# Token statistics computed for all tiles at once, y transposed before the last sums, and fused operations in the normalisations

## What was changed

- `norm` (used in `back` and `tail`) takes the mean and the subtraction in one operation, and the division by D and the addition of eps in another: five operations and the inverse root in place of seven and the root.
- The statistics of `front` (mean, variance and both inverse roots) leave `front`. `token_stats` computes them before the loop, first for tiles 0 and 1, then for the 14 others, 4 tiles in each wide operation. The second call is woven into `elu(0)`, 4 of its operations after each of `elu`'s.
- `front` keeps a subtraction, two multiplications and the addition to `h_all`.
- TensorE transposes y (`y_turned`), and ScalarE copies it (`y_taken`), in step 7 of the recurrence, after the sums over `zprod` and before those over `prod`; before, both came after the recurrence.

```diff
-NORM = 7 + RSQRT
+NORM = 5 + RSQRT
...
+        mean_all = sb("mean_all", [P, NT * ROWS])
+        scale_all = sb("scale_all", [P, 2, NT * ROWS])
+        var_all, x_all, t_all = [lg[:, i].rearrange("p b e -> p (b e)") for i in range(3)]
...
-                a.did(V.tensor_scalar(st[:, 1], st[:, 0], 1.0 / D, None, ALU.mult))
-                yield
-                a.settle()
-                a.did(V.tensor_tensor(cen[:], src, over_d(st[:, 1]), ALU.subtract))
+                a.did(V.scalar_tensor_tensor(out=cen[:], in0=over_d(st[:, 0]), scalar=-1.0 / D, in1=src, op0=ALU.mult,
+                                             op1=ALU.add))
...
-                a.did(V.tensor_scalar(st[:, 2], st[:, 0], 1.0 / D, None, ALU.mult))
-                yield
-                a.settle()
-                a.did(V.tensor_scalar(st[:, 1], st[:, 2], EPS, None, ALU.add))
+                a.did(V.tensor_scalar(st[:, 1], st[:, 0], 1.0 / D, EPS, ALU.mult, ALU.add))
...
+            def token_stats(name, lo, hi):
+
+                a = stage(name, 0)
+                for at in range(lo, hi, STAT_TILES):
+                    n = min(STAT_TILES, hi - at) * ROWS
+                    src = h_all[:, at:at + n // ROWS].rearrange("p t b d -> p (t b) d")
+                    some = slice(at * ROWS, at * ROWS + n)
+                    centred = zprod[:].rearrange("p h s d -> p (h s d)")[:, 0:n * D].rearrange("p (b d) -> p b d", d=D)
+                    a.did(V.tensor_reduce(mean_all[:, some], src, AX, ALU.add))
+                    yield
+                    a.settle()
+                    a.did(V.tensor_scalar(mean_all[:, some], mean_all[:, some], 1.0 / D, None, ALU.mult))
+                    yield
+                    a.settle()
+                    a.did(V.tensor_tensor(centred, src, mean_all[:, some].unsqueeze(2).broadcast_to([P, n, D]), ALU.subtract))
+                    yield
+                    a.settle()
+                    a.did(V.tensor_tensor(centred, centred, centred, ALU.mult))
+                    yield
+                    a.settle()
+                    a.did(V.tensor_reduce(var_all[:, some], centred, AX, ALU.add))
+                    yield
+                    a.settle()
...
+                yield from rsqrt(a, one, x, t)
...
+                yield from rsqrt(a, two, x, t)
+                a.close()
+
             def front(t):
+
                 a = stage("front", t)
-                yield from norm(a, of_tile(t))
-                a.did(V.tensor_tensor(sqr[:], cen[:], over_d(st[:, 3]), ALU.mult))
-
-                a.did(V.tensor_tensor(st[:, 4], st[:, 2], st[:, 3], ALU.mult))
...
-                yield from rsqrt(a, st[:, 5], st[:, 1], st[:, 0])
+                def of(y):
+                    return over_d(y[:, bass.ds(t * ROWS, ROWS)])
+                a.did(V.tensor_tensor(cen[:], of_tile(t), of(mean_all), ALU.subtract))
+                yield
+                a.settle()
+                a.did(V.tensor_tensor(sqr[:], cen[:], of(scale_all[:, 0]), ALU.mult))
+                yield
+                a.settle()
 
                 if not is_first(t):
                     dve.wait_ge(ring_full, fill(t - 2, "oT") + 1)
-                a.did(V.tensor_tensor(onorm[:], sqr[:], over_d(st[:, 5]), ALU.mult))
+                a.did(V.tensor_tensor(onorm[:], sqr[:], of(scale_all[:, 1]), ALU.mult))
+                yield
                 a.did(V.tensor_tensor(of_tile(t), of_tile(t), sqr[:], ALU.add))
                 a.close()
...
+            run(token_stats("stats0", 0, FIRST_STATS))
             run(front(0))
             run(front(1))
-            run(elu(0))
+            stats = token_stats("stats1", FIRST_STATS, NT)
+            weave(elu(0), stats, 4)
+            run(stats)
...
+                    if i == ROWS - 1 and not is_first(t):
+                        y_turned(t - 1)
                     for half in range(2):
                         pe.wait_ge(v_did[f"rec{half}"], t * STEPS[f"rec{half}"] + REC_P2(i))
                         summed(half, prod, i + 1, True).then_inc(h_summed[half], 1)
...
-                if not first:
-                    y_turned(t - 1)
...
+                    if i == ROWS - 1 and not first:
+                        y_taken(t - 1)
...
-                if not first:
-                    y_taken(t - 1)
```

More of the change, by code:

```diff
@@ L97, with stat_steps @@
         NT: ring_order(True, False, False)}
-STEPS = dict(setup=20 + RSQRT + ROWS + 8, encode=9 + RSQRT, front=NORM + 6 + RSQRT, mix=6, dots=2, elu=5, rkprep=2, rksum=4, rdots=15,
+STAT_TILES = 4
+FIRST_STATS = 2
+def stat_steps(tiles):
+    return 5 * -(-tiles // STAT_TILES) + 5 + 2 * RSQRT
+STEPS = dict(setup=20 + RSQRT + ROWS + 8, encode=9 + RSQRT, front=4, stats0=stat_steps(FIRST_STATS), stats1=stat_steps(NT - FIRST_STATS), mix=6, dots=2, elu=5, rkprep=2, rksum=4, rdots=15,
              back=NORM + 2, gates=19, init=2, delta=14, rdelta=13, rec0=74, rec1=74, tail=NORM + 5)
@@ L634, in _ @@
             dve.wait_ge(token_stored, NT)
+            def token_stats(name, lo, hi):
[20 more added lines that the diff above has]
+                    a.settle()
+                var, x, t = var_all[:, lo * ROWS:hi * ROWS], x_all[:, lo * ROWS:hi * ROWS], t_all[:, lo * ROWS:hi * ROWS]
+                one, two = scale_all[:, 0, lo * ROWS:hi * ROWS], scale_all[:, 1, lo * ROWS:hi * ROWS]
+                a.did(V.tensor_scalar(var, var, 1.0 / D, None, ALU.mult))
+                yield
+                a.settle()
+                a.did(V.tensor_scalar(x, var, EPS, None, ALU.add))
+                yield
+                a.settle()
+                yield from rsqrt(a, one, x, t)
+                a.did(V.tensor_tensor(var, var, one, ALU.mult))
+                yield
+                a.settle()
+                a.did(V.tensor_tensor(var, var, one, ALU.mult))
+                yield
+                a.settle()
+                a.did(V.tensor_scalar(x, var, EPS, None, ALU.add))
+                yield
+                a.settle()
+                yield from rsqrt(a, two, x, t)
+                a.close()
@@ L637, in front @@
             def front(t):
                 a = stage("front", t)
-                yield from norm(a, of_tile(t))
-                a.did(V.tensor_tensor(sqr[:], cen[:], over_d(st[:, 3]), ALU.mult))
-                a.did(V.tensor_tensor(st[:, 4], st[:, 2], st[:, 3], ALU.mult))
+                def of(y):
+                    return over_d(y[:, bass.ds(t * ROWS, ROWS)])
+                a.did(V.tensor_tensor(cen[:], of_tile(t), of(mean_all), ALU.subtract))
                 yield
                 a.settle()
-                a.did(V.tensor_tensor(st[:, 4], st[:, 4], st[:, 3], ALU.mult))
+                a.did(V.tensor_tensor(sqr[:], cen[:], of(scale_all[:, 0]), ALU.mult))
@@ L646, in front @@
                 yield
                 a.settle()
-                a.did(V.tensor_scalar(st[:, 1], st[:, 4], EPS, None, ALU.add))
-                yield
-                a.settle()
-                yield from rsqrt(a, st[:, 5], st[:, 1], st[:, 0])
                 if not is_first(t):
                     dve.wait_ge(ring_full, fill(t - 2, "oT") + 1)
-                a.did(V.tensor_tensor(onorm[:], sqr[:], over_d(st[:, 5]), ALU.mult))
+                a.did(V.tensor_tensor(onorm[:], sqr[:], of(scale_all[:, 1]), ALU.mult))
```

## What the kernel has to compute

```python
h = tok(x)                                  # token encoder: (8 rows, 2048 positions, D = 64)
h = h + attn(_layernorm(h), ...)            # attn normalises its input once more (layer_norm with lng, lnb),
                                            # projects to q, k, v, rk, rv, beta, rbeta, and runs a delta-rule scan and
                                            # a recurrent scan over the 8 rows; returns x + out
h = h + ffn(_layernorm(h), ...)             # 16 experts, top 2 by gate; y = x + moe, then a layer norm
...
def _layernorm(x, axis=-1, eps=1e-05):
    m = jnp.mean(x, axis=axis, keepdims=True)
    v = jnp.var(x, axis=axis, keepdims=True)
    return (x - m) / jnp.sqrt(v + eps)
```

## Where the time went without the edit

| what | value |
|---|---|
| median of 3 runs | 2781.18 us (2780.07 to 2790.58) |
| the profiled execution: its own time, its span | 2799.92 us, 2798.0 us |
| VectorE (DVE) busy | 2305.6 us, 82%, 5152 instructions |
| TensorE (PE) busy | 1962.4 us, 70% |
| ScalarE (ACT) busy | 900.4 us, 32% |
| GpSimd (POOL) busy | 377.7 us, 13% |
| mean granted clock of TensorE | 0.817 of full speed |
| chain that ended last | DVE 53%, PE 23%, issue 13%, ACT 6% |

### Profiler output for the unedited kernel

One profiled execution on the slowest core, in us unless ns is written; L12 is line 12 of the kernel. 1 busy time (PEld: TensorE's weight loads), 2 busy tenths in 40 slices (PEclk: granted clock), 3 DMA queues, 4 the chain that ended last, 5 costly groups with the idle time before them and its releaser, 6 DMA issues.

```text
span 2798.0 us, 42675 instructions
## 1 busy us (share of the span) xinstructions
PE 1962.4 (70%) x13746; PEld 1204.3 (43%) x13746; DVE 2305.6 (82%) x5152; ACT 900.4 (32%) x1920; POOL 377.7 (13%) x261
## 2 busy tenths in 40 slices
PE   1784376858685867768685858778686858686665
PEld 1452262626354443526263534536263534535251
DVE  0473889899898989888898989798888979798971
ACT  0343223333342323233333424232333324242212
POOL 0000002020120303020201102030202102030302
PEclk9895597979696988879697979688696969788787
DMA  3000002021111202020211111020201101020202
GB/s 74 0 0 8 8 16 61 16 54 28 32 39 28 51 16 64 19 61 21 54 28 32 40 35 44 15 64 19 61 21 47 35 25 44 14 65 17 65 1 69
DMA packets 101067, 97.36 MB, mean 35 GB/s; under 512 B 38878, under 2 KB 67839, under 8 KB 100609
## 3 DMA queue, kind: packets, MB, share of 16 engines
q1 hardware_dynamic: 100834, 94.33, 13.1%
HBM read 80.64 MB, written 13.63 MB: 34 GB/s over the span
## 4 chain that ended last, share of the span: by engine, by line
DVE 53%; PE 23%; issue 13%; ACT 6%; SPq 3%; DMA 1%; DVEq 0%; POOL 0%; ACTq 0%; POOLq 0%
PE h_ps L1223 6%; DVE prod L839 6%; DVE hs L755 6%; DVE zprod L819 5%; DVE rdots L759 5%; DVE qd L843 4%; DVE prod L858 4%; PE ring_ps L1096 3%; DVE hs L795 2%; SPq L383 2%; PE ring_ps L1128 2%; PE vec_ps L1195 2%; PE l_pair L1266 2%; PE y_ps L1280 1%; PE ring_ps L1183 1%
## 5 line engine op out<-in xcount | busy, mean ns | idle before, releaser
L487 POOL TENSOR_TENSOR gx<-xT,gb 128x512 f32<-128x512 f32 x256 | 377.0, 1475 | 2400.6 <-DMA gb<-g_rows 1798.2
L1223 PE MATMUL h_ps<-prod,ident 128*128 128x128 f32 x2304 | 323.5, 300 | 160.5 <-DVE prod L858 160.5
L1266 PE MATMUL l_pair<-gx,w 64*128 64x512 f32 x1024 | 325.9, 713 | 104.5 <-POOL gx L487 60.0
L1223 PEld LDWEIGHTS h_ps<-prod,ident 128*128 128x128 f32 x2304 | 300.5, 211 | 184.5 <-DVE prod L858 181.8
L1479 ACT ACTIVATE hT<-l_pair 128x1024 f32<-128x1024 f32 x256 | 263.3, 1028 | 301.7 <-PE l_pair L1266 301.6
L1223 PE MATMUL h_ps<-zprod,ident 128*128 128x128 f32 x2304 | 304.3, 288 | 29.6 <-DVE zprod L819 26.4
L1223 PEld LDWEIGHTS h_ps<-zprod,ident 128*128 128x128 f32 x2304 | 278.9, 199 | 85.2 <-issue 45.5
L1280 PE MATMUL y_ps<-hT,w 128*64 128x512 f32 x1024 | 290.8, 648 | 0.1
L839 DVE TENSOR_TENSOR prod<-rk,eh 128x384 f32<-128x384 f32 (+6 forms) x224 | 237.6, 1102 | 15.0 <-ACT eh L1521 13.4
L1096 PE MATMUL ring_ps<-slowT,oT 64*128 64x256 f32 (+1 forms) x768 | 203.6, 496 | 65.3 <-ACT v L1401 38.0
L1266 PEld LDWEIGHTS l_pair<-gx,w 64*128 64x128 f32 x1024 | 89.2, 204 | 267.8 <-issue 225.4
(11 more groups left out here) (194 smaller groups left out, 2946.6 us busy)
## 6 DMA issues: line engine op xcount, KB each, us to landing
gb<-g_rows SPq DMA_DIRECT2D x256, 256.0 KB, 3.9
gram_rows<-exT SPq DMA_DIRECT2D x512, 16.0 KB, 1.8
raw<-gram_rows SPq DMA_DIRECT2D x128, 64.0 KB, 2.3
out_h<-h_all SPq DMA_DIRECT2D x16, 256.0 KB, 2.8
kqT<-in_dft SPq DMA_DIRECT2D x1, 1536.0 KB
w<-in_L_ffn_w SPq DMA_DIRECT2D x3, 512.0 KB
g_rows<-gT SPq DMA_DIRECT2D x16, 64.0 KB, 1.5
prod<-in_phase SPq DMA_DIRECT2D x1, 873.0 KB
```

The costliest lines, as they stand in the source:

```text
L487: pool.tensor_tensor(gx[e % 2][:], xT[:], gb[slot][:, e % CHUNK, :], ALU.mult).then_inc(gx_ready, 1)
L1223: mm = T_.matmul(h_ps[half][:, 0:HH * DH], ident[:], src[:, half * HH:(half + 1) * HH, j, :], start=(j == 0 and not last), stop=(j == m - ...
L1266: mm = T_.matmul(l1_ps[a], w1[rows, e, :], gx[e % 2][rows, :], start=True, stop=True)
```

## On the chip

The edit saved 3.5% of the run time.

The changed kernel took 2686.31 us (median of 4 runs, 2682.69 to 2696.93) beside 2785.88 us for the kernel before: a ratio of 0.9648, 95% interval 0.9607 to 0.9688, about 99 us less. The profiled executions spanned 2688.0 us and 2798.0 us.

A forecast was written before the change was run, and what follows sets the result against it. VectorE, busy 82% of the span, was taken to bound most of each tile, TensorE's sums the turn and the recurrence's first steps. Sum: -22 - 2 - 45 + 14 = -55 us, giving 2726 us, range 2700 to 2757.

The forecast's parts named there:

- right side: Sign of the whole forecast: faster was given a chance of 0.92, same 0.05, slower 0.03.
- The step that failed: Turn of the loop: most of VectorE's wait for y, about 5.4 us a turn, returns as a wait for `vec_ps`.
- y's move: Turn of the loop: copy and four transposes no longer delay the h transposes, 1.5 us, 15 times, about 22 us less.
- The front in the recurrence: Inside the recurrence: fewer wide and small operations, 4.5 us a tile, taken as 3.2, so 14 x 3.2 = 45 us less.
- the 31 us that the prediction had for the statistics: Statistics out of the loop: 45 us less in the recurrences against 14 us more before the loop.
- The start of the loop: Before the recurrence: statistics of 14 tiles take some 34 us, partly hidden, and push the first Gram products: 14 us more.
- The wait of 37.8 us for the first values: Ahead of the loop: this wait hides the rest of the statistics' small work.
- The fused normalisations: Other normalisations: saved operations fall into the same wait at the turn and give perhaps 2 us at the end.

## Afterwards

### Why the prediction was wrong: right side, cause missed

The prediction was 2726 us (2700 to 2757), 55 us less than before; measured were 2686.31 us beside 2785.88 us, ratio 0.9648 (0.9607 to 0.9688), 99 us less.

**The main cause.** The move of y's transposes ahead of the last sums made the kernel faster: with this part alone it took 2706.11 us beside 2797.76 us, ratio 0.9696 (0.9633 to 0.9758), some 85 us less. The statistics taken out of the loop alone gave 0.9996 (0.9958 to 1.0035), the fused normalisations alone 0.9991 (0.9952 to 1.0031). And the larger part of what the move gave at the turns of the loop is TensorE's clock. A turn is the time from the end of VectorE's recurrence of one tile to the start of the next tile's own work. Before, TensorE stood still for 0.84 us (the copy of y) and, after four short transposes, for 3.1 to 3.6 us more at the turn, ahead of the transposes of the recurrence's result (the h transposes). In 9 of 14 turns its granted clock then was 0.50 (1.2 GHz) all the way from VectorE's read of `vec_ps`, the TensorE result that it needs next after `tail` (the norm behind the experts), to its copy of the gate logits, and that stage took 19.0 us. With y early TensorE stands still once, for 1.6 to 2.2 us, the clock stays at 1.00 (2.4 GHz) for some 21 us behind the end of the recurrence, and the stage takes 13.1 us in the usual turn.

**The step that failed.** The prediction said that most of the 5.4 us wait for y in each turn would come back as a wait for `vec_ps`, and that 1.5 us a turn, 22 us in all, would be left. It had the place of the return wrong: with y early the wait for `vec_ps` is 10.5 us in all, against 13.0 us before, and what came back is idle time of VectorE's own at the loop's jump (below). That the sum of waits still came out nearly right is luck. A turn of the kernel before with the last sums and that stage at their short lengths took 42.7 us (4.29 + 12.50 + 13.49 + 12.44), the usual turn after 40.8 us (3.22 + 12.04 + 13.13 + 12.44): 1.9 us, of which 1.1 us is the wait and most of the rest fused operations, since VectorE and no longer TensorE sets the turn. But a common slow turn of the kernel before took 48.4 us (5.92 + 12.69 + 18.98 + 10.79). The other 5.7 us are the clock, and this is the term that the sum had at nothing: 1.6 us in the last sums, which VectorE sat out in its wait for y (5.46 us at a granted clock of 0.69 where other turns have 3.84 us at 1.00), and the rest behind them. The nine slow turns before took together 49 us more than nine turns of 42.7 us. The trace before told it: of two neighbouring turns one had 19.0 us from the read of `vec_ps` to the gate logits and the next 14.7 us, with the same instructions. I took the durations of one slow turn as fixed.

**How the clock is shown, and how far.** Two runs hold y still and change only TensorE's idle time behind the last sums. With y late and sixteen useless transposes over the loop's jump, slow stages fell from 9 to 3 of 14 turns and the time to a ratio of 0.995 (0.9909 to 0.9991). With y early and the h transposes held back, 4 of 14 turns were slow again (46.1 to 48.5 us), and the ratio was 0.9887 (0.979 to 0.9983) in place of 0.9648; the turns of that run that were not slow took 40.7 to 41.4 us, as without the delay, so the loss there is the clock and not the path. Useless work ahead of the last sums, where y's transposes went, gave nothing that can be measured (0.9968, 0.9928 to 1.0007): it is the idle time behind the sums that matters, not the work moved in front of them. The traces of all eight kernels say the same: ahead of the h transposes the clock fell in none of 28 turns in which TensorE had stood still for 0.8 to 2.0 us, and in all of 52 in which it had for 3.1 to 4.2 us. The filler recovered 14 us by the ratio, 25 us by the means and 30 us by the medians, of the some 85 us that y's move gives, so the exact split between clock and wait rests on the stage times, not on a run. This also stays open: in every turn of every kernel TensorE goes to 1.2 GHz for 30 us or more sooner or later. In the kernel before that begins either 8 to 16 us behind the end of the recurrence (the slow turns) or at 23 to 26 us (most others), in the kernel after at 21 us in most turns; the idle time at the turn goes with the early start, but what picks one turn of the kernel before and spares the next was not found. The Trainium skill, page "TensorE: Matmul & The Clock Gate", section "What's actually happening", says that the throttled state is the default and that activity releases it, with 1.2 and 2.4 GHz as the two states; the trace agrees on the two states, with granted clocks of 0.50 and 1.00 and h transposes of 418 ns before and 273 ns after at the median.

**The wait for y turned into a cost of VectorE's own.** It fell from 133.0 us to 51.2 us, all of it at the very end. In its place stand 35.5 us of "issue", 3.1 to 3.4 us in each of the 11 turns from tile 2 to tile 12, where the loop jumps; the turns behind tiles 1, 13 and 14, in which it does not jump back, show 0.27, 0.37 and 0.09 us. This time lay under the wait before. So 4.3 us of wait in a turn with the high clock were worth 1.1 us where the loop jumps. The Trainium skill, page "Runtime: NRT & Kernel Launch", section "Instruction fetch mechanics", says that a taken branch whose target is not in the engine's current window of instructions forces a fetch before execution goes on; the 3.2 us fit that, but no run here separates the fetch from other costs of the jump.

**The front in the recurrence was taken too high.** The prediction gave it 3.2 us a tile, 45 us. With the statistics alone out of the loop the recurrences shrank by 20 us (1314.6 to 1294.3), 1.45 us in each of 14 tiles. The rest went into waits and longer operations: the wait for ScalarE's exponentials grew from 13.4 to 35.9 us, the product behind it from 1102 to 1174 ns at the mean (224 of them, 16 us), and the first 512-wide multiplication left in the front took 1572 ns at the median where the same multiplication took 658 before. Both come with GpSimd: every long execution began while GpSimd's own 512-wide multiplication (`gx`) was under way and ended after it. That holds for 13 of the 16 multiplications of the front (1509 to 1609 ns), while the three that overlapped none took 680 to 693 ns. Of the 224 products, 33 were so lengthened before and 46 with the statistics out of the loop; against their shortest forms this cost 33 us before and 49 us then, which is the whole 16 us. The prediction had no such term. So the 31 us that the prediction had for the statistics (45 less, 14 more) came to nothing that can be measured, and this error hid part of the one in y's move: 55 us forecast stands against 99 us, while for y's move alone it is 22 against some 85.

**The start of the loop was charged too high, on the right side.** The prediction charged 14 us. VectorE came to the first tile's `init`, its first products for the recurrence, 4.1 us later after than before; over all eight profiles it came at 311 us at the mean of the three with the new statistics and at 303 us at the mean of the five without, 8 us, where those five alone spread over 6 us. The wait of 37.8 us for the first values shrank to 11.9 us and took most of the statistics in, as forecast.

**The fused normalisations** were forecast at 2 us. Alone they give nothing that can be measured, though `tail` to the read of `vec_ps` takes 12.0 us in most turns in place of 12.5. Once y is early, with VectorE setting more of the turn, that half microsecond a turn stands (12.5 with y early alone, 12.0 with the whole change). Together the statistics and the fused operations carried the kernel from 0.9696 (0.9633 to 0.9758) to 0.9648 (0.9607 to 0.9688), two intervals that overlap.

### What to carry to other kernels

Read the granted clock beside every stage that ends on TensorE before using its durations: where the same stage has two lengths in different turns (here 13.5 and 19 us), closing an idle gap of a few microseconds just ahead of it may be worth more than the wait that goes with it. Before counting a removed wait as gain, look for what lies under it on the waiting engine, such as the jump of its own loop (3.2 us of 4.3 here). Small operations woven between the steps of a chain that waits for another engine's answer anyway are worth a fraction of their length when they go; here a third of the estimated 4.5 us a tile.

### What the runs showed of the hardware that was not expected

- Where the loop jumps back, VectorE stood idle for 3.1 to 3.4 us (11 turns) with nothing in the profile to wait for, and for 0.1 to 0.4 us in the three turns without a jump back. TensorE stood idle for 3.1 to 3.6 us there when short work stood ahead of it, but for 1.6 to 2.3 us when 32 matmuls of the last sums (3.84 us) or sixteen filler transposes (1.91 us) stood there, and for 0.8 to 1.4 us with y early behind last sums of 5.47 us. This fits queued work that covers part of a jump; no run tests it.
- The 32 matmuls of the last sums took 3.84 us in some turns and 5.46 us in others, with the same operands. The difference is the clock: the granted clock over them was 1.00 where they took 3.84 us and 0.69 where they took 5.46 us, and in the one turn before where it was 0.56 they took 6.57 us. Turns with 3.84 us and with 5.46 us are found both among those that had a slow stage afterwards and among those that had not.
- Useless transposes on TensorE, 16 in each of 15 turns, made the kernel faster, by little: 0.995 (0.9909 to 0.9991).
- One 512-wide operation, the first multiplication of the new `front`, took 0.68 to 0.69 us in its first three executions and 1.57 to 1.62 us in the 13 that followed, 12 of them inside the loop. The three overlapped no work of GpSimd, and each of the 13 began 0.20 to 0.25 us after a GpSimd operation of 1.27 us had begun and ended some 0.5 us after that one's end. No run takes GpSimd's work away, so that it is the cause is read from the overlap alone.
